# One piece of work of GpSimd and nine of VectorE at other places in a fused LSTM and GRU

## The chip, the cores and the metric

The kernel runs on one core of one Trainium2 chip. The metric is the device time of one execution in microseconds. Besides TensorE (matrix products) the core has VectorE, ScalarE and GpSimd for elementwise work and SyncE (SP), whose queue issues most DMAs. Each engine runs its own list of instructions in order; semaphores hold one engine until another has got so far. In the profile PE is TensorE, DVE is VectorE, ACT is ScalarE and POOL is GpSimd.

## What is computed

An LSTM with residual, and over its output a GRU with residual, both over 128 steps with a batch of 32 and a width of 512, in float32:

```
# x: (32, 128, 512), cond: (32, 512)
def lstm_step(h, c, x_t):                     # h starts as cond, c as 0
    a = x_t @ Wx + b + h @ Wh                 # Wx, Wh: (512, 2048)
    i, f, o, g = sigmoid(a0), sigmoid(a1), sigmoid(a2), tanh(a3)
    c = f * c + i * g
    h = o * tanh(c)
y = x + lstm(x)
def gru_step(h, y_t):                         # h starts as 0, v* = cond @ C* + b*
    z = sigmoid(y_t @ W_z + h @ U_z + vz)
    r = sigmoid(y_t @ W_r + h @ U_r + vr)
    hh = tanh(y_t @ W + (r * h) @ U + vh)
    h = (1 - z) * h + z * hh
out = y + gru(y)
```

## The kernel before

**Ticks.** The two recurrences run side by side: tick t does step t of the LSTM and step s = t - 1 of the GRU. Every engine has a function `tick(t, n, i)`, called for 129 ticks; what stands there is the order of its instructions. q = t % 4 is the place in a group of four steps. A state has 128 partitions (four column blocks by 32 of the batch) and 128 columns.

**Products in parts.** From the first steps on, operands are split into a high and a low part in f16, and a product is three passes: high by high, high by low, low by high. Until tick 8 the GRU's products, and until tick 3 the LSTM's, use the weights as given in float32; then the parts must be there. Of a weight, ScalarE makes the high parts (`w_high`, `u_high`) and VectorE the low ones (`w_low(g, half)`, `u_low(g, half)`, L673: one scalar_tensor_tensor of 128x1024 each, gate g, half of its rows). There are six of w and six of u, spread over ticks 5 to 8 (T_WU_SCALE is 4).

**T.** From tick 28 (FW) on the LSTM's input product is done with seven products of blocks in place of eight (a scheme of Winograd's kind), which wants four differences of blocks of Wx: T1 = b12 - b11, T3 = b22 - b12, T2 = b22 - T1, T4 = b21 - T2, 128x2048 each. In tick 9 (T_AGAIN) SP loads Wx again into `stage`, once the low parts of w and u are made. GpSimd makes the T matrices (`make_t`, L384, two operations of 128x1024 for each, in ticks 11 to 14, T_MADE being 11). Then `t_high(p)` on ScalarE and `t_low(p)` on VectorE split them in 16 quarters, by the tables T_HIGH and T_LOW (ticks 12 to 23).

**One tick.** TensorE: `ps_l<-wh,h2T` (the LSTM's recurrent product), `ps_g<-w,y2T`, `ps_g<-u,g2T` (z and r), the next step's input product, `ps_g<-u,rg2T`. VectorE, in this order, beside what ScalarE does between:

- sums of the gates from PSUM (two instructions, L676), `ig_fc` (L882), the cell (L884, `tg_cell`), a low part of T (`t_low`, if it is due)
- `zr` from PSUM (L676), `h_nat`, `hT`, `rg`, `rgT` (transposes of 32x32 blocks), the high and low part `rg2T` (L670, L673), the low part `h2T`, `keep` (L924)
- work by groups: at q = 0 x is transposed (L705) and its scales are made, at q = 2 the low part `x2T`, at q = 3 the maximum of x (L701)
- `cand` from PSUM, after ScalarE's tanh `zc` (L959) and `g_nat` (L962, the new state, semaphore `g_done`), `gT` (L967), after ScalarE's high part the low part `g2T` (L673)

VectorE's g of its tick t falls in the first microseconds of TensorE's tick t + 1. Here a tick is named by TensorE's `ps_l<-wh,h2T`, which opens it.

GpSimd: `add_out` (oT = y + g, L378, waits for gT), yT (L418, waits for hT), `y_scaled` (L423), the low part `y2T` (L426, waits for ScalarE's high part), and in its ticks 11 to 14 two operations of `make_t` behind it.

Of the kernel before, what the change touches and what calls it, by code (L numbers as in the profile page):

```python
# [5 lines left out]
def lstm_then_gru(nc, x, cond, wx, wh, b0, w_z, u_z, c_z, b_z, w_r, u_r, c_r, b_r, w_h, u_h, c_h, b_h, out):  # L6
# [4 lines left out]
    ALU = mybir.AluOpType  # L11
# [5 lines left out]
    K = D // P  # L17
# [3 lines left out]
    LAG = 1  # L21
# [29 lines left out]
    with ExitStack() as ctx:  # L51
# [104 lines left out]
        again_in = sem("again_in")  # L156
        t_made = sem("t_made")
# [45 lines left out]
        g_done = sem("g_done")  # L203
# [76 lines left out]
            return xs[:, P * n:P * n + P].rearrange("p (m c) -> p m c", m=2)  # L280


        T_AGAIN, T_MADE = 9, 11
        QUARTERS = 4
        T_HIGH = {12: (0,), 13: (1,), 14: (2, 3), 15: (4, 5), 16: (6, 7), 18: (8, 9), 19: (10, 11), 20: (12, 13), 21: (14,), 22: (15,)}
        T_LOW = {13: (0,), 14: (1,), 15: (2,), 16: (3, 4), 17: (5, 6), 18: (7,), 19: (8,), 20: (9, 10), 21: (11, 12), 22: (13, 14), 23: (15,)}
# [65 lines left out]
        @block.gpsimd  # L352
        def _(pool):
            for j in range(J):
                pool.dma_start(h_nat[rows(j), :].rearrange("b (k p) -> b k p", k=K), cond.rearrange("b (k j p) -> j b k p", k=K, j=J)[j]
                               ).then_inc(h0_in, 16)
            for j in range(J):
                pool.dma_start(term0[rows(j), :, :].rearrange("b g (k p) -> b (g k) p", k=K),
                               b0.rearrange("(o n j p) -> j o n p", o=1, n=GL * K, j=J)[j].to_broadcast([B, GL * K, B])
                               ).then_inc(bias0_in, 16)  # L360
            for g, b in enumerate((b_z, b_r, b_h)):
                for j in range(J):
                    pool.dma_start(term1[rows(j), P * g:P * g + P].rearrange("b (k p) -> b k p", k=K),
                                   b.rearrange("(o k j p) -> j o k p", o=1, k=K, j=J)[j].to_broadcast([B, K, B])
                                   ).then_inc(bias1_in, 16)

            for r in range(2):
                pool.sem_inc(out_done[r], 16 * J)

            pool_made = [0]  # L370

            def add_out(s, m, group):

                pool.wait_ge(gT_done, s + 1)
                r, q = m // Q, m % Q
                if q == 0 and (s >= 2 * Q):
                    pool.wait_ge(o_done, group - 1)
                nc.gpsimd.tensor_tensor(oT[:, r, q, :], yT[:, q, :], gT[:, m % 2, :], ALU.add).then_inc(oT_done, 1)  # L378

            def make_t(to, of, less):  # L380
                for k in range(2):
                    if pool_made[0] >= 2:
                        pool.wait_ge(t_made, pool_made[0] - 1)
                    nc.gpsimd.tensor_tensor(to[:, k, :], of[:, k, :], less[:, k, :], ALU.subtract).then_inc(t_made, 1)  # L384
                    pool_made[0] += 1

            def make_s(r, group):

                a11, a12, a21, a22 = blocks(xT[:, r, :])
                s1, s2, s3, s4 = (in_pairs(m) for m in range(4))  # L390
                before = 4 * (group - NG_W)
                pool.wait_ge(xT_done, group + 1)
                if group > NG_W:
                    pool.wait_ge(xs_lo, group - NG_W)
                else:
                    pool.wait_ge(t_split, 4 * QUARTERS)
                nc.gpsimd.tensor_tensor(s1, a21, a22, ALU.add).then_inc(xs_done, 1)
                nc.gpsimd.tensor_tensor(s3, a11, a21, ALU.subtract).then_inc(xs_done, 1)
                pool.wait_ge(xs_done, before + 1)
                nc.gpsimd.tensor_tensor(s2, s1, a11, ALU.subtract).then_inc(xs_done, 1)  # L400
                pool.wait_ge(xs_done, before + 3)
                nc.gpsimd.tensor_tensor(s4, a12, s2, ALU.subtract).then_inc(xs_done, 1)

            def tick(t, n, i):
                q, r = n % Q, n // Q
                group = 2 * i + r
                if t > LAG:
                    m = (n - LAG - 1) % U
                    add_out(t - LAG - 1, m, (t - LAG - 1) // Q)
                if runs_lstm(t):  # L410
                    pool.wait_ge(hT_done, t + 1)
                    if q == 0:
                        pool.wait_ge(xT_done, group + 1)
                    if Q <= t < F + Q:

                        pool.wait_ge(zr_ps, t - Q + 1)
                        pool.wait_ge(oT_done, t - Q + 1)
                    nc.gpsimd.tensor_tensor(yT[:, q, :], xT[:, r, P * q:P * q + P], hT[:, n % 2, :], ALU.add  # L418
                                            ).then_inc(yT_done, 1)
                if F <= t < T:  # L420
                    pool.wait_ge(yT_done, t + 1)
                    pool.wait_ge(scg_done, group + 1)
                    nc.gpsimd.tensor_scalar(y_scaled[:, n % 2, :], yT[:, q, :], a_y(r), None, ALU.mult  # L423
                                            ).then_inc(y_scaled_done, 1)
                    pool.wait_ge(y_hi, t + 1 - F)
                    nc.gpsimd.tensor_tensor(y2T[:, q, LO, :], y_scaled[:, n % 2, :], y2T[:, q, HI, :], ALU.subtract  # L426
                                            ).then_inc(y_lo, 1)
                if t == T_MADE:
                    pool.wait_ge(again_in, 16 * K)
                    make_t(t1, b12, b11)  # L430
                if t == T_MADE + 1:
                    make_t(t3, b22, b12)
                if t == T_MADE + 2:

                    make_t(t2, b22, t1)
                if t == T_MADE + 3:
                    make_t(t4, b21, t2)
                if q == Q - 1 and NG_W <= group + 2 < NG:
                    make_s(r, group + 2)

                if t == T - 1:
                    pool.wait_ge(h_done, T)
                    nc.gpsimd.tensor_tensor(y_nat[:], x_nat[:, r, P * q:P * q + P], h_nat[:], ALU.add).then_inc(y_nat_done, 1)

            ticks(tick)

        @block.scalar
        def _(act):
# [54 lines left out]

            def t_high(p):
                n = p // QUARTERS
                act.wait_ge(t_made, 2 * n + 2)
                if n == N_T2:

                    act.wait_ge(t_split, QUARTERS + QUARTERS // 2)
                if n == N_T4:  # L510
                    act.wait_ge(t_split, 2 * QUARTERS)
                hi_part(quarter(t_parts[n][:, HI], p), quarter(t_whole[n], p), col["a_wx"], t_hi)
# [53 lines left out]
            def tick(t, n, i):  # L566
                s, q, r = t - LAG, n % Q, n // Q
                group = 2 * i + r
                if runs_lstm(t):
# [3 lines left out]
                    nc.scalar.activation(ifo, ifo, ACT.Sigmoid).then_inc(ifo_done, 1)  # L573
                    act.wait_ge(cell_done, t + 2)
                    nc.scalar.activation(tanh_c[:], cell, ACT.Tanh).then_inc(tanh_c_done, 1)  # L575
                if t > T_MADE + 1 and t in T_HIGH:
                    t_high(T_HIGH[t][0])
                if t == T_WH:
                    after_state(t)
# [14 lines left out]
                if (q == 1 and 0 < group < NG_W - 1) or t == 2:  # L594
# [2 lines left out]
                    if t >= 2 * Q:  # L597
                        act.wait_ge(gates_ps, t - 1)
                    nc.scalar.mul(x2T[:, 1 - r, HI, :], xT[:, 1 - r, :], a_x(1 - r)).then_inc(x_hi, 1)
                if t == T_MADE + 1:  # L600
                    t_high(T_HIGH[t][0])
                elif len(T_HIGH.get(t, ())) > 1:
                    t_high(T_HIGH[t][1])
# [22 lines left out]
        def _(dve):  # L626
# [94 lines left out]
            def w_low(g, half):  # L721
                dve.wait_ge(w1_hi, g + 1)
                k = slice(K // HALVES * half, K // HALVES * (half + 1))
                lo_part(w12[:, LO, k, g, :], by_gate(w_raw[g])[:, k], col["a_w"], w12[:, HI, k, g, :]).then_inc(w1_split, 1)
# [24 lines left out]
            def after_state(t):  # L749
# [5 lines left out]
                if t == T_WH:  # L755
# [11 lines left out]
                    dve.wait_ge(cond_ps, 1)  # L767
                    link(nc.vector.tensor_tensor(term1[:], ps_c[:, 0:GG * P], term1[:], ALU.add))

            def after_keep(t):  # L770
                if t == T_WH + 1:
                    wh_low(2, 1)
                if t == T_WU_SCALE:
                    weight_scale(2, 2 * K, GG, "a_w", w1_scale)
                if t == T_WU_SCALE + 1:
                    w_low(0, 0)
                if t == T_WU_SCALE + 2:
                    w_low(1, 1)
                if t == T_WU_SCALE + 3:
                    u_low(0, 0)  # L780
                if t == T_WU_SCALE + 4:
                    u_low(1, 1)

            def after_cand(t):
                if t == T_WH:
# [9 lines left out]
                    w_low(0, 1)  # L795
                    w_low(1, 0)
                if t == T_WU_SCALE + 2:
                    w_low(2, 0)
                    w_low(2, 1)
                if t == T_WU_SCALE + 3:  # L800
                    u_low(0, 1)
                    u_low(1, 0)
                if t == T_WU_SCALE + 4:
                    u_low(2, 0)
                    u_low(2, 1)

            H1, H2 = slice(0, 2 * P), slice(2 * P, 4 * P)

# [38 lines left out]
            def tick(t, n, i):  # L847
# [31 lines left out]
                if lstm:  # L879
# [2 lines left out]
                    nc.vector.tensor_tensor(ig_fc[:], gates[:, 0:2 * P], tg_cell[:], ALU.mult).then_inc(ig_fc_done, 1)  # L882
                    dve.wait_ge(ig_fc_done, t + 1)
                    nc.vector.tensor_tensor(cell, ig_fc[:, 0:P], ig_fc[:, P:2 * P], ALU.add).then_inc(cell_done, 1)  # L884
                if t in T_LOW:
                    t_low(T_LOW[t][-1])
                if t == T_WH:

                    new_state(t, n)
# [366 lines left out]
```

## Time and profile before

| | |
|---|---|
| runs | 1215.18, 1216.85 and 1539.86 us; median 1216.85 |
| profiled execution | 1216.41 us, its span 1214.6 us |
| TensorE (PE) busy | 1174.8 us, 97% of the span |
| VectorE (DVE) | 997.6 us, 82% |
| ScalarE (ACT) | 465.0 us, 38% |
| GpSimd (POOL) | 346.0 us, 28% |
| granted TensorE clock | 0.993 over the span |

The profile is of one execution. Times in its rows are from the span's start. A row of a timeline has the start, the duration, engine, line, operation and tiles; what stands in brackets at the end is the engine's idle time ahead of the row and what ended it. An instruction that is held back by something other than a semaphore shows this as a longer duration.

### The profile page before, as it was taken

The numbers are of one execution on the slowest core, as the hardware profiler recorded it, in microseconds if no ns is written. First come the engines' busy times: TensorE is split into PE (matmuls) and PEld (weight loads), VectorE is DVE, ScalarE is ACT, GpSimd is POOL, SyncE is SP. The second block draws the span as 40 slices with busy tenths as digits, with TensorE's granted clock in tenths as the row PEclk, the third lists the DMA queues.
The fourth block names the chain that finished last, engine by engine and source line by source line (L and its number), as shares of the span: only waits on it lengthen the run. The fifth ranks groups of instructions, "written<-read, shape, count | busy, mean of one in ns | idle before, by whom it ended". The sixth has DMA issues, their size and how long they took to land.

```text
span 1214.6 us, 76116 instructions
## 1 busy us (share of the span) xinstructions
PE 1174.8 (97%) x34774; PEld 864.5 (71%) x34774; DVE 997.6 (82%) x2922; ACT 465.0 (38%) x1119; POOL 346.0 (28%) x628
## 2 busy tenths in 40 slices
PE   5899988999999999999999999999999999999997
PEld 1467654666777777777777877777777777787775
DVE  2768788887888888888888888888888888888876
ACT  5565333443333333333333333333333333333332
POOL 3100254222323323223232323323232232323221
PEclk9899999999999999999999999999999999999999
DMA  9901311101111101111110111111011111101001
GB/s 311 324 10 21 142 20 21 19 5 21 22 22 22 22 8 17 22 22 21 22 22 8 18 22 22 21 22 20 8 20 22 22 22 21 20 7 20 13 13 21
DMA packets 142674, 44.21 MB, mean 36 GB/s; under 512 B 135888, under 2 KB 136144, under 8 KB 140816
## 3 DMA queue, kind: packets, MB, share of 16 engines
q1 hardware_dynamic: 140656, 38.68, 13.3%
q8 instruction: 272, 4.46, 1.5%
q0 software_dynamic: 640, 0.53, 0.2%
q14 instruction: 50, 0.41, 0.1%
q10 hardware_dynamic: 1056, 0.13, 0.1%
HBM read 30.93 MB, written 8.39 MB: 32 GB/s over the span
## 4 chain that ended last, share of the span: by engine, by line
PE 89%; DVE 5%; SPq 3%; DMA 1%; issue 1%; ACT 1%; POOL 0%; DVEq 0%; POOLq 0%
PE ps_g L986 38%; PE ps_l L986 29%; PE ps_l L1049 16%; PE ps_g L995 3%; PE ps_c L1049 3%; SPq L298 2%; DMA o_area<-in_L_cond_C_dram 1%; PE ps_l L995 1%; DVE g_nat L962 1%; DVE zc L959 1%; SPq L302 1%; DVE zr L676 0%; DVE rgT L908 0%; ACT zr L582 0%; DVE rg L906 0%
## 5 line engine op out<-in xcount | busy, mean ns | idle before, releaser
L986 PE MATMUL ps_l<-wh,h2T 128*32 128x512 f16 x5952 | 344.5, 379 | 0.0
L986 PE MATMUL ps_g<-w,y2T 128*32 128x384 f16 x5760 | 255.9, 326 | 0.0
L986 PEld LDWEIGHTS ps_l<-wh,h2T 128*32 128x32 f16 x5952 | 154.9, 97 | 134.2 <-issue 1.3
L418 POOL TENSOR_TENSOR yT<-xT,hT 128x128 f32<-128x128 f32 x128 | 61.8, 483 | 568.0 <-DVE hT L840 568.0
L986 PEld LDWEIGHTS ps_g<-w,y2T 128*32 128x32 f16 x5760 | 159.1, 97 | 87.6
L986 PE MATMUL ps_g<-u,g2T 128*32 128x256 f16 x5760 | 179.1, 273 | 7.5 <-ACT g2T L614 7.5
L986 PEld LDWEIGHTS ps_g<-u,g2T 128*32 128x32 f16 x5760 | 155.1, 97 | 23.9 <-ACT g2T L614 8.0
L676 DVE SCALAR_TENSOR_TENSOR zr<-ps_g,sc,term 128x256 f32<-128x256 f32 x128 | 61.9, 484 | 82.2 <-PE ps_g L986 76.6
L378 POOL TENSOR_TENSOR o_area<-yT,gT 128x128 f32<-128x128 f32 x127 | 58.2, 458 | 218.4 <-DVE gT L967 217.4
L986 PE MATMUL ps_g<-u,rg2T 128*32 128x128 f16 x5760 | 102.5, 219 | 7.0 <-DVE rg2T L670 6.2
L614 ACT ACTIVATE g2T<-gT,sc 128x128 f16<-128x128 f32 x120 | 48.3, 402 | 146.2 <-DVE gT L967 146.2
L986 PEld LDWEIGHTS ps_g<-u,rg2T 128*32 128x32 f16 x5760 | 86.6, 97 | 17.2 <-DVE rg2T L670 10.0
L608 ACT ACTIVATE cand<-cand 128x128 f32<-128x128 f32 x128 | 39.7, 310 | 145.4 <-DVE cand L676 145.2
L582 ACT ACTIVATE zr<-zr 128x256 f32<-128x256 f32 x128 | 53.4, 417 | 108.5 <-DVE zr L676 107.5
L426 POOL TENSOR_TENSOR y2T<-y_scaled,y2T 128x128 f16<-128x128 f32 x120 | 73.1, 610 | 49.6 <-ACT y2T L593 49.6
L676 DVE SCALAR_TENSOR_TENSOR gates<-ps_l,sc,stage 128x128 f32<-128x128 f32 x200 | 87.0, 477 | 0.4
L1049 PE MATMUL ps_l<-stage 128*32 128x256 f16 x2400 | 83.9, 273 | 0.0
L1049 PE MATMUL ps_l<-wx,x2T 128*32 128x256 f16 x2400 | 83.9, 273 | 0.0
L575 ACT ACTIVATE tanh_c<-tg_cell 128x128 f32<-128x128 f32 x128 | 39.7, 310 | 109.1 <-DVE tg_cell L884 109.1
L423 POOL TENSOR_SCALAR y_scaled<-yT,sc 128x128 f32<-128x128 f32 x120 | 77.1, 643 | 11.8
L593 ACT CAST y2T<-y_scaled 128x128 f16<-128x128 f32 x120 | 35.8, 298 | 106.6 <-POOL y_scaled L423 106.6
L673 DVE SCALAR_TENSOR_TENSOR g2T<-gT,sc,g2T 128x128 f16<-128x128 f32 x120 | 42.2, 352 | 40.5 <-ACT g2T L614 38.0
(128 smaller groups left out, 1866.2 us busy)
## 6 DMA issues: line engine op xcount, KB each, us to landing
x_nat<-in_x_dram SPq DMA_DIRECT2D x126, 64.0 KB, 2.7
out_dram<-o_area SPq DMA_DIRECT2D x124, 64.0 KB, 1.9
wh<-in_L_cond_Wx_dram SPq DMA_DIRECT2D x4, 1024.0 KB, 11.7
stage<-in_L_cond_Wx_dram SPq DMA_DIRECT2D x4, 1024.0 KB, 8.6
w<-in_L_cond_Wh_dram SPq DMA_DIRECT2D x3, 1024.0 KB, 20.2
u<-in_L_cond_Wh_dram SPq DMA_DIRECT2D x1, 1024.0 KB, 24.7
stage<-in_L_cond_W_z_dram SPq DMA_DIRECT2D x1, 1024.0 KB, 8.5
stage<-in_L_cond_W_r_dram SPq DMA_DIRECT2D x1, 1024.0 KB, 7.9
```

What stands on the lines that cost most here:

```text
L378: nc.gpsimd.tensor_tensor(oT[:, r, q, :], yT[:, q, :], gT[:, m % 2, :], ALU.add).then_inc(oT_done, 1)
L418: nc.gpsimd.tensor_tensor(yT[:, q, :], xT[:, r, P * q:P * q + P], hT[:, n % 2, :], ALU.add).then_inc(yT_done, 1)
L423: nc.gpsimd.tensor_scalar(y_scaled[:, n % 2, :], yT[:, q, :], a_y(r), None, ALU.mult).then_inc(y_scaled_done, 1)
L426: nc.gpsimd.tensor_tensor(y2T[:, q, LO, :], y_scaled[:, n % 2, :], y2T[:, q, HI, :], ALU.subtract).then_inc(y_lo, 1)
L575: nc.scalar.activation(tanh_c[:], cell, ACT.Tanh).then_inc(tanh_c_done, 1)
L582: nc.scalar.activation(zr[:], zr[:], ACT.Sigmoid).then_inc(zr_done, 1)
L614: nc.scalar.mul(g2T[:, HI, :], gT[:, s % 2, :], a_g(m_next // Q)).then_inc(g_hi, 1)
L673: return nc.vector.scalar_tensor_tensor(lo, value, scale, hi, ALU.mult, ALU.subtract)
L676: return nc.vector.scalar_tensor_tensor(to, ps, scale, term, ALU.mult, ALU.add)
L986: mm = nc.tensor.matmul(bank[B * j:B * j + B, c0:c1].rearrange("p (n c) -> p n c", c=B), still(a, k), moving(b, k, j), start=opens and (a, ...
L995: mm = nc.tensor.matmul(bank[rows(j), c0:c0 + weights.shape[1] // J].rearrange("p (n c) -> p n c", c=B), still[:, B * chunk:B * chunk + B] ...
L1049: mm = nc.tensor.matmul(bank[rows(j), 2 * P * half:2 * P * half + 2 * P].rearrange("p (n c) -> p n c", c=B), operand(a, k), weights(b, k). ...
```

## The change

Two things move. GpSimd's eight operations for T no longer stand in pairs at the end of its ticks 11 to 14 but singly at the start of its ticks 12 to 19, and each waits for `g_done`, that is for the g_nat of VectorE's tick before. ScalarE's `t_high` waits for the half of T that it reads instead of the whole. And in ticks 6 to 8 VectorE makes one or two low parts of w and u right behind the cell (`after_cell`), so that fewer stand behind `keep` or behind `cand`. The core of the diff:

```
-        T_AGAIN, T_MADE = 9, 11
+        T_AGAIN, T_MADE = 9, 12
...
-            def make_t(to, of, less):
-                for k in range(2):
-                    if pool_made[0] >= 2:
-                        pool.wait_ge(t_made, pool_made[0] - 1)
-                    nc.gpsimd.tensor_tensor(to[:, k, :], of[:, k, :], less[:, k, :], ALU.subtract).then_inc(t_made, 1)
-                    pool_made[0] += 1
+            def make_t(n, k):
+                to, of, less = ((t1, b12, b11), (t3, b22, b12), (t2, b22, t1), (t4, b21, t2))[n]
+                if 2 * n + k >= 2:
+                    pool.wait_ge(t_made, 2 * n + k - 1)
+                nc.gpsimd.tensor_tensor(to[:, k, :], of[:, k, :], less[:, k, :], ALU.subtract).then_inc(t_made, 1)
...
             def tick(t, n, i):
                 q, r = n % Q, n // Q
                 group = 2 * i + r
+                if T_MADE <= t < T_MADE + 8:
+                    if t == T_MADE:
+                        pool.wait_ge(again_in, 16 * K)
+                    pool.wait_ge(g_done, t - LAG + 1)
+                    make_t((t - T_MADE) // 2, t % 2)
                 if t > LAG:
                     m = (n - LAG - 1) % U
                     add_out(t - LAG - 1, m, (t - LAG - 1) // Q)
...
-                if t == T_MADE:
-                    pool.wait_ge(again_in, 16 * K)
-                    make_t(t1, b12, b11)
...
-                act.wait_ge(t_made, 2 * n + 2)
+                act.wait_ge(t_made, 2 * n + 1 + p % QUARTERS // 2)
...
+            def after_cell(t):
+                if t == T_WU_SCALE + 2:
+                    w_low(1, 1)
+                if t == T_WU_SCALE + 3:
+                    u_low(0, 0)
+                if t == T_WU_SCALE + 4:
+                    u_low(1, 1)
+                    u_low(2, 0)
+                if t in T_LOW:
+                    t_low(T_LOW[t][-1])
```

On GpSimd, around the start of tick 12, before (stage is T's area, o_area holds oT):

```order
L426 TENSOR_TENSOR y2T<-y_scaled,y2T 128x128
L384 TENSOR_TENSOR stage<-stage 128x1024 x2
L378 TENSOR_TENSOR o_area<-yT,gT 128x128
L418 TENSOR_TENSOR yT<-xT,hT 128x128
L423 TENSOR_SCALAR y_scaled<-yT,sc 128x128
```

and now:

```order
L431 TENSOR_TENSOR y2T<-y_scaled,y2T 128x128
L384 TENSOR_TENSOR stage<-stage 128x1024
L376 TENSOR_TENSOR o_area<-yT,gT 128x128
L423 TENSOR_TENSOR yT<-xT,hT 128x128
L428 TENSOR_SCALAR y_scaled<-yT,sc 128x128
```

One operation of T is left at this place, and it waits for g_done (before: for the reload alone); the other seven follow at the same place of the next seven ticks.

On VectorE, tick 8, from the cell to the transpose of g, before (u is the low part of the GRU's recurrent weights; eleven rows of the chain between are left out):

```order
L884 TENSOR_TENSOR tg_cell<-ig_fc 128x128
L676 SCALAR_TENSOR_TENSOR zr<-ps_g,sc,term 128x256
...
L924 SCALAR_TENSOR_TENSOR keep<-zr,g_nat 128x128
L673 SCALAR_TENSOR_TENSOR u<-stage,cols,u 128x2x512
...
L676 SCALAR_TENSOR_TENSOR cand<-ps_g,sc,term 128x128
L673 SCALAR_TENSOR_TENSOR u<-stage,cols,u 128x2x512 x2
L959 TENSOR_TENSOR zc<-zr,cand 128x128
L962 TENSOR_TENSOR g_nat<-zc,keep 128x128
```

and now:

```order
L885 TENSOR_TENSOR tg_cell<-ig_fc 128x128
L668 SCALAR_TENSOR_TENSOR u<-stage,cols,u 128x2x512 x2
L671 SCALAR_TENSOR_TENSOR zr<-ps_g,sc,term 128x256
...
L924 SCALAR_TENSOR_TENSOR keep<-zr,g_nat 128x128
L668 SCALAR_TENSOR_TENSOR u<-stage,cols,u 128x2x512
...
L671 SCALAR_TENSOR_TENSOR cand<-ps_g,sc,term 128x128
L959 TENSOR_TENSOR zc<-zr,cand 128x128
L962 TENSOR_TENSOR g_nat<-zc,keep 128x128
```

Two low parts moved from behind cand to behind the cell; in ticks 6 and 7 one did. The number of instructions is the same, and TensorE's order is unchanged.

## Rows read from the trace of the kernel before

**Rows 1.** Waits of TensorE: line, awaited; us in total, times, longest.
```profile
PE ps_g L986 <- ACT g2T L614: 7.5, 5, 2.0
PE ps_g L986 <- DVE rg2T L670: 6.2, 9, 1.4
```

**Rows 2.** Busy times by stretch: its length, each engine's busy us, clock.
```profile
157.12:241.08 83.96, 74.39 (x1943) 46.14 (x1935) 71.58 (x176) 32.22 (x78) 35.90 (x41) 1.00 0.09 16
128.03:138.90 10.87, 9.47 (x249) 5.94 (x242) 9.40 (x27) 2.99 (x9) 2.11 (x4) 1.00 0.49 191
```

**Rows 3.** Timeline of TensorE: starts of ticks 10, 12, 14, and tick 9's wait.
```profile
133.80 1.49 PE L986 MATMUL ps_g<-u,g2T 128*32 128x256 f16 x48 [1.05 <-ACT g2T L614]
...
138.90 2.78 PE L986 MATMUL ps_l<-wh,h2T 128*32 128x512 f16 x48
...
157.12 2.78 PE L986 MATMUL ps_l<-wh,h2T 128*32 128x512 f16 x48
...
180.29 2.76 PE L986 MATMUL ps_l<-wh,h2T 128*32 128x512 f16 x48
```

**Rows 4.** Timeline of GpSimd: T's first two operations, one oT, one y2T.
```profile
157.21 4.75 POOL L384 TENSOR_TENSOR stage<-stage 128x1024 f32<-128x1024 f32 x2
...
174.12 0.46 POOL L378 TENSOR_TENSOR o_area<-yT,gT 128x128 f32<-128x128 f32 x1 [0.90 <-DVE gT L967]
...
439.71 0.43 POOL L426 TENSOR_TENSOR y2T<-y_scaled,y2T 128x128 f16<-128x128 f32 x1 [0.41 <-ACT y2T L593]
```

**Rows 5.** Timeline of VectorE: end of its ticks 10 and 11.
```profile
147.69 0.75 DVE L673 SCALAR_TENSOR_TENSOR x2T<-xT,sc,x2T 128x512 f16<-128x512 f32 x1
...
148.78 0.34 DVE L676 SCALAR_TENSOR_TENSOR cand<-ps_g,sc,term 128x128 f32<-128x128 f32 x1
...
149.82 0.29 DVE L962 TENSOR_TENSOR g_nat<-zc,keep 128x128 f32<-128x128 f32 x1
...
156.79 0.68 DVE L701 TENSOR_REDUCE raw<-x_nat 128x1 bf16<-128x512 f32 x1
...
158.11 1.62 DVE L959 TENSOR_TENSOR zc<-zr,cand 128x128 f32<-128x128 f32 x1 [0.38 <-ACT cand L608]
159.77 2.34 DVE L962 TENSOR_TENSOR g_nat<-zc,keep 128x128 f32<-128x128 f32 x1
```

**Rows 6.** Timeline of VectorE: from gT of its tick 12 to cand of 13.
```profile
173.73 0.31 DVE L967 STREAM_TRANSPOSE gT<-g_nat 128x128 f32<-128x128 f32 x1
...
174.85 0.87 DVE L676 SCALAR_TENSOR_TENSOR gates<-ps_l,sc,term 128x128 f32<-128x128 f32 x2
176.31 0.42 DVE L882 TENSOR_TENSOR ig_fc<-gates,tg_cell 128x256 f32<-128x256 f32 x1 [0.59 <-ACT gates L573]
...
176.98 0.74 DVE L673 SCALAR_TENSOR_TENSOR stage<-stage,cols 128x512 f16<-128x512 f32 x1
177.64 0.48 DVE L676 SCALAR_TENSOR_TENSOR zr<-ps_g,sc,term 128x256 f32<-128x256 f32 x1
...
180.12 0.28 DVE L924 SCALAR_TENSOR_TENSOR keep<-zr,g_nat 128x128 f32<-128x128 f32 x1
180.52 0.35 DVE L676 SCALAR_TENSOR_TENSOR cand<-ps_g,sc,term 128x128 f32<-128x128 f32 x1
```

**Rows 7.** Timeline of VectorE at other places: ticks 8, 12, 16 and 41.
```profile
124.78 0.48 DVE L676 SCALAR_TENSOR_TENSOR zr<-ps_g,sc,term 128x256 f32<-128x256 f32 x1 [0.81 <-PE ps_g L995]
...
129.87 2.47 DVE L673 SCALAR_TENSOR_TENSOR u<-stage,cols,u 128x1024 f16<-128x1024 f32 x2
...
168.03 0.71 DVE L705 STREAM_TRANSPOSE xT<-x_nat 128x512 f32<-128x512 f32 x1
...
213.39 0.71 DVE L705 STREAM_TRANSPOSE xT<-x_nat 128x512 f32<-128x512 f32 x1
214.82 0.34 DVE L676 SCALAR_TENSOR_TENSOR cand<-ps_g,sc,term 128x128 f32<-128x128 f32 x1
...
439.72 0.57 DVE L673 SCALAR_TENSOR_TENSOR h2T<-hT,sc,h2T 128x128 f16<-128x128 f32 x1
```

More of the change, by code:

```diff
@@ L368, in _ @@
                 pool.sem_inc(out_done[r], 16 * J)
-            pool_made = [0]
             def add_out(s, m, group):
@@ L427, in tick @@
                                             ).then_inc(y_lo, 1)
-                if t == T_MADE:
-                    pool.wait_ge(again_in, 16 * K)
-                    make_t(t1, b12, b11)
[L431 to L437, printed above, removed]
                 if q == Q - 1 and NG_W <= group + 2 < NG:
@@ L575, in tick @@
                     nc.scalar.activation(tanh_c[:], cell, ACT.Tanh).then_inc(tanh_c_done, 1)
-                if t > T_MADE + 1 and t in T_HIGH:
+                if t > T_MADE and t in T_HIGH:
                     t_high(T_HIGH[t][0])
@@ L599, in tick @@
                     nc.scalar.mul(x2T[:, 1 - r, HI, :], xT[:, 1 - r, :], a_x(1 - r)).then_inc(x_hi, 1)
-                if t == T_MADE + 1:
+                if t == T_MADE:
                     t_high(T_HIGH[t][0])
@@ L777, in after_keep @@
                 if t == T_WU_SCALE + 2:
-                    w_low(1, 1)
+                    w_low(2, 0)
                 if t == T_WU_SCALE + 3:
-                    u_low(0, 0)
+                    u_low(0, 1)
                 if t == T_WU_SCALE + 4:
-                    u_low(1, 1)
+                    u_low(2, 1)
             def after_cand(t):
@@ L797, in after_cand @@
                 if t == T_WU_SCALE + 2:
-                    w_low(2, 0)
                     w_low(2, 1)
                 if t == T_WU_SCALE + 3:
-                    u_low(0, 1)
                     u_low(1, 0)
-                if t == T_WU_SCALE + 4:
-                    u_low(2, 0)
-                    u_low(2, 1)
             H1, H2 = slice(0, 2 * P), slice(2 * P, 4 * P)
@@ L884, in tick @@
                     nc.vector.tensor_tensor(cell, ig_fc[:, 0:P], ig_fc[:, P:2 * P], ALU.add).then_inc(cell_done, 1)
-                if t in T_LOW:
-                    t_low(T_LOW[t][-1])
+                after_cell(t)
                 if t == T_WH:
```

## The prediction

> **What bounds the kernel now.** I read the waits of TensorE first. TensorE is busy for 97% of the span (table above), and of its few waits behind the recurrences the two large ones are 7.5 us for the high half of g2T and 6.2 us for rg2T [rows 1]. The reader is to see that nothing else here can be won by moving work: TensorE's own work is untouched by the change. Then I looked for where these waits lie, with the busy times by stretch. From 157.12 to 241.08 us eight ticks (12 to 19) take 83.96 us; in the tick that starts at 128.03 (tick 9) 10.87 us pass [rows 2]. An undisturbed tick is 9.11 us: ticks 10 and 11 run from 138.90 to 157.12 [rows 3]. So ticks 12 to 19 are 83.96 - 72.88 = 11.08 us over, and tick 9 is 1.76 us over. Their sum, 12.8 us or 1.1% of the span, is the most this change can give if it costs nothing.
>
> Third, the timelines of GpSimd and VectorE say why. Two operations of T take 4.75 us from 157.21 on [rows 4]. Under them VectorE's zc takes 1.62 us and g_nat 2.34 us [rows 5], where a free g_nat takes 0.29. zc ends at 159.73, just as the first of the two T operations is through (157.21 + 2.38 = 159.59), and g_nat ends at 162.11, 0.15 us after the second (161.96). The same shows with short operations: h2T, a scalar_tensor_tensor with two operands in SBUF, starts at 439.72 beside GpSimd's y2T of 439.71 to 440.14 and ends at 440.29 [rows 4, 7]. So a VectorE instruction with two SBUF tensors that comes while GpSimd is reading waits until GpSimd is through, and then ends about 0.15 us later. In tick 9 the cause is another one: two low parts of u (2.47 us) stand between cand and zc [rows 7].
>
> **The change, part 1: where T's operations go.** All eight T operations stay, 2.38 us each. They leave the place of zc and g_nat and now start behind g, one to a tick, in ticks 12 to 19. A wait released by VectorE reaches GpSimd in 0.08 us (gT ends at 174.04, the add starts at 174.12 [rows 4, 6]). With G the end of g_nat, a T operation then lies from G + 0.08 to G + 2.46. What does VectorE want in this time? gT, a transpose with one operand, at once; then the low part of g2T, which is the same instruction as the held h2T with two SBUF operands. I take it as held too: it ends at G + 2.46 + 0.15 = G + 2.61. Behind it in VectorE's order stand the gates sums, the cell, a low part of T, and zr. That is the new wait: what was lost ahead of g is now lost, in smaller pieces, behind it.
>
> Does it reach TensorE? The step from the gates sums to ig_fc is 1.46 us (174.85 to 176.31), to the low part of T 0.67, and to zr 0.66 more; from zr to the next tick's first product is 2.65 (177.64 to 180.29) [rows 3, 6]. Consecutive VectorE rows overlap by 0.08 (the low part of 176.98 ends at 177.72, zr starts at 177.64), so the gates sums start at G + 2.53 and zr at G + 2.53 + 1.46 + 0.67 + 0.66 = G + 5.32. After zr comes keep, 2.48 us on [rows 6], so VectorE is free at zr + 2.70. Then m us of other work precede cand, and cand to the end of g_nat takes 1.33 (148.78 to 150.11 [rows 5]). Here m depends on the tick: 1.43 for turning x and its scales (213.39 to 214.82 [rows 7]), 1.09 for x2T (147.69 to 148.78 [rows 5]), 0.60 for the maximum of x (0.68 less the overlap of 0.08 [rows 5]), and none in the fourth, where cand waits for TensorE and starts 0.23 into its tick (180.52 against 180.29 [rows 3, 6]). One round of this loop is 2.70 + m + 1.33 + 5.32 = 9.35 + m; TensorE's own round is 9.11. So now VectorE sets the tick: 10.78, 9.53, 10.44 and 9.95 us.
>
> Tick by tick: tick 12 has no low part of T behind its cell and follows an early g (156.79 + 0.60 + 1.33 = 158.72), so zr is at 163.38, and the tick keeps its 9.11. Tick 13 starts at 166.23; VectorE is free at 166.08, g ends at 166.08 + 1.43 + 1.33 = 168.84, zr is at 174.16 and tick 14 starts at 176.81: 10.58. Ticks 14 to 19 are 9.53, 10.44, 9.95, 10.78, 9.53 and 10.44. The sum of the eight is 80.36, 7.48 over, where before it was 11.08. **Part 1 gives 3.6 us.** ScalarE's high parts now wait for halves of T, each made in an earlier tick or just behind the g that opens theirs, and the add of oT, pushed behind T, is wanted two ticks later: both are hidden by that, and each would cost what is late at its reader if it weren't.
>
> **Part 2: low parts behind the cell.** In ticks 6 to 8 no low part is saved; each is put at a place where VectorE waits anyway. In tick 8 zr waits 0.81 us for its product [rows 7], and one low part fewer ahead of zc in tick 7 makes the cell 1.2 us earlier still. Two low parts (2.47 - 0.08 = 2.39 us) fit behind the cell but for about 0.3. Their old place ahead of zc is then empty, except that zc now waits some 0.4 to 0.5 for ScalarE's tanh, as in other ticks. So g in front of tick 9's recurrent product is 2.4 - 0.3 - 0.5 = 1.6 us earlier, more than that product's wait of 1.05 [rows 3] and what follows it. I take all of tick 9's 1.76. If the cover were missing (zr of tick 8 later than its rg can bear), the two low parts would cost up to those 0.3 us in tick 8. The reload of wx on SP's queue waits for these low parts and starts earlier too; nothing waits for it now. **Part 2 gives 1.8 us.**
>
> **Sum.** 3.6 + 1.8 = 5.4 us. The profiled execution took 1216.41 (the median shown is 1216.85), so 1216.4 - 5.4 = 1211.0 us.
>
> **The rivals.** First, *g2T is not held* (chance 0.12). Of the held rows most are tensor_tensor; that this very instruction never lay under a T operation before leaves room. Then the gates sums start at G + 1.16 (G lies 0.04 ahead of gT, the step from zc's end to g_nat's start in rows 5, so at 173.69; the sums start at 174.85 [rows 6]), and ig_fc only meets the add of oT that now follows T, some 0.2. The round is 2.70 + m + 1.33 + 3.95 + 0.2 = 8.18 + m, which passes 9.11 only with m = 1.43 (by 0.5) and 1.09 (by 0.16), twice each: 1.3 over. That gives 11.08 - 1.3 + 1.76 = 11.5 us: 1204.9. Against it stands the h2T row.
>
> Second, *the add of oT goes ahead of the held g2T* (chance 0.08). The add, 0.46 us [rows 4], waits on GpSimd behind T; if GpSimd keeps going, g2T ends 0.46 later, in seven ticks fully and in tick 12 by 0.26: 3.5 us. 1214.5. Against it, zc ended between two T operations that stood back to back [rows 4, 5], so VectorE's waiting instruction came first. The Trainium skill, "SBUF — State Buffer", section "Who interferes with whom", says that the pair of ports shared by the two engines goes to whichever issued first, for a whole instruction. By that g2T, issued while T runs, goes ahead of the add and the sum stays at 1211.0; by an add that goes first it is 1214.5. The zc row agrees with the page.
>
> Third, on the other side, *the transpose gT is held as well* (chance 0.05). It starts 0.04 us behind g, so it would end at G + 2.61 instead of G + 0.35; the gates sums would follow 2.26 us later than in rows 6, at G + 3.42 instead of 2.53. 0.89 more in seven ticks and 0.69 in tick 12 are 6.9 us, more than the 5.4 gained: 1217.9, slower than before. It decides from 0.7 us a tick on. Against it: the transpose of x that lay partly under a T operation, at 168.03, took 0.71 us, as the free one at 213.39 [rows 7]. That row reaches under the T operation only with its second half, so it doesn't settle it. By the same section of that page a VectorE instruction with one SBUF input does not contend outside its two-port modes, which gives 1211.0; the row agrees as far as it goes.
>
> That *part 2 does nothing*, since something else holds tick 9, would give 1212.8, inside the range of the likeliest case.
>
> **How the numbers follow.** The likeliest case, g2T held and nothing else, has 0.70; its own range is 1208.5 to 1213.5, from 0.2 us either way in eight ticks and the 1.7 us between the two lower runs in the table. With 0.12, 0.08 and 0.05 for the rivals, 0.05 is left for a wait that I don't see. The range 1204 to 1216 takes in the first two rivals and leaves out the third and the unseen. All these cases lie within 2% of the time before (24 us), which is about what a measurement of this kernel can tell from no change: within 2% 0.97, faster 0.01, slower 0.02 for the unseen.
>
> **What would show it.** In the profile after: zc and g_nat at 0.29 in ticks 11 to 14 (right if so); eight single T operations of about 2.4 us, each 0.08 behind g; g2T's low part near 1.8 us in eight ticks, ending 0.15 behind T; gT at 0.31; zr at G + 5.3; ticks 12 to 19 summing to about 80 us, with TensorE's waits on rg2T, not on g2T; tick 9 at 9.1 us. A g2T row of 0.35 with T beside it would make the prediction wrong on the good side, a gT row of 2 us on the bad one.

## The result, and the profile after

The changed kernel takes 1212.5 us (median; 1211.03 to 1214.41) where the kernel before takes 1215.98 in the same comparison. The ratio is 0.9976, its interval 0.9968 to 0.9985: a real gain of about 3.5 us, and within 2%. The forecast was 1211.0, with a range of 1204 to 1216. The profiled execution took 1213.73 us, its span 1211.9.

Busy times by stretch in the kernel after: start and end of the stretch, its length, the busy time of TensorE, its weight loads, VectorE, ScalarE and GpSimd (with instructions), the granted clock, the share of the DMA engines and GB/s. The stretches are tick 9, tick 10 and ticks 12 to 19.

```profile
128.60:137.85 9.25, 9.25 (x249) 5.96 (x242) 7.39 (x25) 2.99 (x9) 2.42 (x4) 1.00 0.81 318
137.85:148.94 11.09, 9.30 (x253) 6.84 (x245) 5.99 (x20) 3.58 (x9) 2.18 (x5) 1.00 0.29 120
158.06:238.51 80.45, 74.37 (x1945) 49.39 (x1936) 68.81 (x175) 31.85 (x78) 36.00 (x40) 1.00 0.09 15
```

Against [rows 2], ticks 12 to 19 went from 83.96 to 80.45 us (3.51 less) and tick 9 from 10.87 to 9.25 (1.62 less). But tick 10, an undisturbed 9.11 before, now takes 11.09: 1.98 more. Together that is -3.15. The two profiled executions differ by 1216.41 - 1213.73 = 2.7, the medians by 3.5. Most of what the profiled pair lacks lies ahead of tick 9, which starts at 128.03 us before and at 128.60 after; that start varies from one execution to the next, from 125.6 to 128.7 in traces of the experiments that do the same work up to there.

The waits of TensorE after (line, awaited; us in total, times, longest) name the new one:

```profile
PE ps_g L986 <- DVE rg2T L665: 8.8, 11, 1.4
...
PE ps_g L986 <- issue: 2.2, 2, 1.8
```

The waits on g2T of [rows 1] are gone, those on rg2T grew from 6.2 to 8.8, and 2.2 us (before: 0.5) have "issue" as their releaser, which is time in which TensorE waited for nothing that the profile shows. The longer of the two waits lies in tick 10, as TensorE's timeline shows:

```profile
137.85 2.78 PE L986 MATMUL ps_l<-wh,h2T 128*32 128x512 f16 x48
140.44 1.00 PE L986 MATMUL ps_g<-w,y2T 128*32 128x384 f16 x19
143.22 1.46 PE L986 MATMUL ps_g<-w,y2T 128*32 128x384 f16 x29 [1.79 <-issue]
```

TensorE stops for 1.79 us in the middle of a product, after 19 of its 48 matmuls.

VectorE's timeline from zc on, one round of the loop that the prediction worked out:

```profile
169.32 0.29 DVE L959 TENSOR_TENSOR zc<-zr,cand 128x128 f32<-128x128 f32 x1 [0.38 <-ACT cand L603]
169.64 0.29 DVE L962 TENSOR_TENSOR g_nat<-zc,keep 128x128 f32<-128x128 f32 x1
169.97 0.31 DVE L967 STREAM_TRANSPOSE gT<-g_nat 128x128 f32<-128x128 f32 x1
170.82 1.71 DVE L668 SCALAR_TENSOR_TENSOR g2T<-gT,sc,g2T 128x128 f16<-128x128 f32 x1 [0.54 <-ACT g2T L609]
172.46 0.86 DVE L671 SCALAR_TENSOR_TENSOR gates<-ps_l,sc,term 128x128 f32<-128x128 f32 x2
173.91 0.43 DVE L883 TENSOR_TENSOR ig_fc<-gates,tg_cell 128x256 f32<-128x256 f32 x1 [0.59 <-ACT gates L568]
...
175.24 0.48 DVE L671 SCALAR_TENSOR_TENSOR zr<-ps_g,sc,term 128x256 f32<-128x256 f32 x1
```

and GpSimd's beside it:

```profile
170.01 2.37 POOL L384 TENSOR_TENSOR stage<-stage 128x1024 f32<-128x1024 f32 x1 [2.29 <-DVE g_nat L962]
172.34 0.51 POOL L376 TENSOR_TENSOR o_area<-yT,gT 128x128 f32<-128x128 f32 x1
```

G, the end of g_nat, is 169.93. T starts at G + 0.08 and ends at 172.38; g2T's low part ends at 172.53, 0.15 later; the gates sums start at G + 2.53 and zr at G + 5.31. zc, g_nat and gT are free. Over ticks 12 to 19 the eight g2T rows have a mean of 1773 ns, where gT has 312.

### The profile page after: what moved, and what is told of

Same layout as the page of the kernel before. It is cut to its first block, busy times and chain, and to the rows that moved or that the text cites. A ratio compares the mean times of both kernels' runs of the same rounds, so it can differ in the third digit from the quotient of the medians.

```text
span 1211.9 us, 76123 instructions
## 1 busy us (share of the span) xinstructions
PE 1174.7 (97%) x34774; PEld 868.1 (72%) x34774; DVE 995.2 (82%) x2922; ACT 464.9 (38%) x1119; POOL 346.8 (29%) x628
## 3 DMA queue, kind: packets, MB, share of 16 engines
q8 instruction: 272, 4.46, 1.5%
## 4 chain that ended last, share of the span: by engine, by line
PE 87%; DVE 4%; SPq 3%; issue 2%; DMA 1%; ACT 1%; POOL 1%; DVEq 0%; POOLq 0%
PE ps_g L986 37%; PE ps_l L986 28%; PE ps_l L1049 16%; PE ps_g L995 3%; PE ps_c L1049 3%; SPq L298 2%; DMA o_area<-in_L_cond_C_dram 1%; PE ps_l L995 1%; SPq L302 1%; DVE zr L671 0%; DVE gates L671 0%; POOL stage L384 0%; ACT zr L577 0%; DVE rgT L908 0%; DVE rg L906 0%
## 5 line engine op out<-in xcount | busy, mean ns | idle before, releaser
L986 PEld LDWEIGHTS ps_g<-u,rg2T 128*32 128x32 f16 x5760 | 86.7, 96 | 20.2 <-DVE rg2T L665 14.2
L668 DVE SCALAR_TENSOR_TENSOR g2T<-gT,sc,g2T 128x128 f16<-128x128 f32 x120 | 53.5, 446 | 40.6 <-ACT g2T L609 38.0
## 6 DMA issues: line engine op xcount, KB each, us to landing
wh<-in_L_cond_Wx_dram SPq DMA_DIRECT2D x4, 1024.0 KB, 11.3
```

The lines of the kernel that those rows point to most:

```text
L668: return nc.vector.scalar_tensor_tensor(lo, value, scale, hi, ALU.mult, ALU.subtract)
L986: mm = nc.tensor.matmul(bank[B * j:B * j + B, c0:c1].rearrange("p (n c) -> p n c", c=B), still(a, k), moving(b, k, j), start=opens and (a, ...
```

## The experiments

A theory had been formed from these two traces: (a) GpSimd's T operation holds g2T's low part because both read from SBUF, the memory in which the tiles lie, and that alone lengthens ticks 12 to 19; (b) part 2 gains tick 9 and gives it back in tick 10, because the reload of wx now starts 0.64 us into tick 9 (before: 4.41) and meets the fetch of TensorE's instructions, which also come by DMA. The rivals: the loss in tick 10 comes from part 1 or from elsewhere, and T's operations cost something else than port time.

### Each part alone

Part 1 alone: `after_cell` is undone, the low parts stand where they stood before.

```
...
-                after_cell(t)
+                if t in T_LOW:
+                    t_low(T_LOW[t][-1])
```

> Only T's operations move; the low parts of w and u stay at their old places. Theory (g2T is held under each T operation; the changed kernel gives part of its gain back in tick 10 because the reload of wx starts earlier and TensorE runs out of instructions there): ticks 12 to 19 sum to 80.4 us as in the changed kernel, tick 9 is back at 10.9 us, the reload starts near 132.4 us, tick 10 is 9.1 us with no wait of TensorE put down to issue; 3.6 us less than before, ratio 0.997. Rival (the wait in tick 10 has to do with T's new places, or comes by chance): it shows here too, and the time is only some 1.7 us under before.

Part 2 alone: T's operations stand in pairs in GpSimd's ticks 11 to 14 again, and `t_high` waits for the whole T. (Of the nine low parts in ticks 6 to 8 that the title counts, seven change their places; the last of tick 6 and of tick 7 stay.)

```
-        T_AGAIN, T_MADE = 9, 12
+        T_AGAIN, T_MADE = 9, 11
...
```

> Only the low parts of w and u move; T stays in pairs in ticks 11 to 14. Theory: tick 9 is 9.2 us, the reload starts near 129.2 us as in the changed kernel, TensorE has a wait put down to issue of about 1.8 us in tick 10, ticks 12 to 19 stay at 84 us, and the time is that of before within 0.5 us (1.6 gained, 1.9 lost): ratio 1.000. Rival (the wait in tick 10 is not tied to the earlier reload): tick 10 is 9.1 us and the time is 1.6 us under before, ratio 0.9987.

Part 1 alone: ratio 0.9969 (0.9959 to 0.9979). Part 2 alone: 1.0005 (0.9996 to 1.0014). Busy times by stretch of part 1 alone, ticks 9, 10 and 12 to 19:

```profile
128.85:139.73 10.88, 9.47 (x249) 5.93 (x242) 9.40 (x27) 2.99 (x9) 2.12 (x4) 1.00 0.51 188
139.73:148.84 9.11, 9.11 (x256) 6.34 (x248) 6.12 (x20) 3.58 (x9) 2.29 (x5) 1.00 0.59 244
157.95:238.31 80.36, 74.24 (x1944) 46.85 (x1936) 68.72 (x175) 31.86 (x78) 35.85 (x40) 1.00 0.09 15
```

and of part 2 alone, ticks 9 and 10:

```profile
127.50:136.90 9.40, 9.29 (x249) 6.04 (x242) 7.43 (x25) 3.14 (x9) 2.50 (x5) 1.00 0.82 315
136.90:147.86 10.96, 9.31 (x255) 6.88 (x246) 5.97 (x19) 3.42 (x9) 2.10 (x5) 1.00 0.30 120
```

So the whole measured gain is part 1's. Part 2 shortens tick 9 by 1.5 us and lengthens tick 10 by 1.9, with the same stop of TensorE (1.65 us, on "issue"), whether part 1 is there or not.

### What T's operations cost, and why

No T at all (T's area keeps what it held, GpSimd only raises the semaphore):

```
-                nc.gpsimd.tensor_tensor(to[:, k, :], of[:, k, :], less[:, k, :], ALU.subtract).then_inc(t_made, 1)
+                pool.sem_inc(t_made, 1)
```

> The changed kernel without T's eight operations: the semaphore is raised in their place, so T keeps the raw blocks of wx and the rest of the work is the same. Theory (all that ticks 12 to 19 are over comes from T's operations): g2T's low part at 0.35 us, ticks 12 to 19 sum to 72.9 us; 7.5 us under the changed kernel, a span near 1204.4. Rival (the low parts of T or the new waits of ScalarE carry part of it): more than 74 us remain.

A single run of 1203.92 us; ticks 12 to 19 take 72.93, eight undisturbed ticks. All of the 7.5 us by which these ticks of the changed kernel exceed that comes from T's operations. Tick 10 keeps its 1.79 us, so T has no part in that.

Then, is it the reading? First a fill of T's area in place of the subtraction:

```
-                nc.gpsimd.tensor_tensor(to[:, k, :], of[:, k, :], less[:, k, :], ALU.subtract).then_inc(t_made, 1)
+                nc.gpsimd.memset(to[:, k, :], 0.0).then_inc(t_made, 1)
```

> The changed kernel with each T operation replaced by a fill of the same 128x1024 area with zeros, so GpSimd writes there and reads nothing. Theory (the reading of GpSimd holds VectorE's second operand, as the Trainium skill, SBUF - State Buffer, Who interferes with whom, says of an instruction with two SBUF inputs): g2T's low part stays at 0.35 us even where the fill lies beside it, ticks 12 to 19 near 73 us. Rival (any work of GpSimd on SBUF holds it): g2T ends 0.15 us behind the fill wherever that lasts longer than 0.8 us. If the fill is shorter than 0.8 us, the run tells nothing on this.

A single run of 1206.74, ticks 12 to 19 at 72.93 and g2T free. It decided nothing: the fill takes only 0.95 us, and was nearly through (160.99) when g2T started (160.74). So the fill was put later, to wait for gT:

```
-                    pool.wait_ge(g_done, t - LAG + 1)
+                    pool.wait_ge(gT_done, t - LAG)
```

> As the run with the fill (zeros in T's place, so T is left out), but the fill waits for gT instead of g, so that it lies from G + 0.43 to about G + 1.38, right over g2T's low part, which is due at G + 0.8. Theory (a GpSimd instruction that only writes doesn't hold VectorE): g2T's low part takes 0.35 us in all eight ticks. Rival (any work of GpSimd on SBUF holds it): about 0.7 us, ending 0.15 us behind the fill.

and, as a control, a subtraction as short as the fill (384 of 1024 columns) at the same place:

```
-                nc.gpsimd.tensor_tensor(to[:, k, :], of[:, k, :], less[:, k, :], ALU.subtract).then_inc(t_made, 1)
+                c = slice(0, 384)
+                nc.gpsimd.tensor_tensor(to[:, k, c], of[:, k, c], less[:, k, c], ALU.subtract).then_inc(t_made, 1)
```

> The control for the fill: at the same place (behind gT) a subtraction of T, but of 384 columns alone, so most of T is left as raw blocks; it lasts about 1.0 us like the fill, and reads two operands. Theory: g2T's low part ends 0.15 us behind it, taking about 0.75 us, in all eight ticks. Rival (length and place don't matter, or reading doesn't): 0.35 us.

Timelines of GpSimd and of VectorE with the later fill:

```profile
159.16 0.95 POOL L384 MEMSET stage<- 128x1024 f32 x1 [1.94 <-DVE gT L967]
```
```profile
159.51 0.35 DVE L668 SCALAR_TENSOR_TENSOR g2T<-gT,sc,g2T 128x128 f16<-128x128 f32 x1 [0.47 <-ACT g2T L609]
```

and with the short subtraction:

```profile
160.35 1.00 POOL L385 TENSOR_TENSOR stage<-stage 128x384 f32<-128x384 f32 x1 [1.96 <-DVE gT L968]
```
```profile
160.67 0.82 DVE L669 SCALAR_TENSOR_TENSOR g2T<-gT,sc,g2T 128x128 f16<-128x128 f32 x1 [0.47 <-ACT g2T L610]
```

Under the fill, which covers it whole, g2T takes its free 0.35. Under a subtraction of about the same length, placed alike, it takes 0.82 and ends at 161.49, 0.14 after the subtraction (161.35). Over the eight ticks the means are 351 and 751 ns. GpSimd's reading holds it, not its writing. The Trainium skill, "SBUF — State Buffer", section "Who interferes with whom", says the same: a VectorE instruction with two SBUF inputs contends with a GpSimd instruction that reads SBUF and not with one that only writes it. The two runs agree.

### Shorter holds, and another place

Each T operation cut in two of 512 columns (ScalarE's `t_high(p)` then waits for `p + 1`):

```
...
-                    pool.wait_ge(t_made, 2 * n + k - 1)
-                nc.gpsimd.tensor_tensor(to[:, k, :], of[:, k, :], less[:, k, :], ALU.subtract).then_inc(t_made, 1)
+                    pool.wait_ge(t_made, 2 * (2 * n + k) - 2)
+                for c in (slice(0, N2 // 2), slice(N2 // 2, N2)):
+                    nc.gpsimd.tensor_tensor(to[:, k, c], of[:, k, c], less[:, k, c], ALU.subtract).then_inc(t_made, 1)
...
```

> The changed kernel with each T operation cut into two of 128x512, back to back at the same place. Theory (the low part of g2T waits for one GpSimd operation, and gets through between two): g2T's low part takes about 0.6 us instead of 1.78, ends 0.15 us behind the first half, the round of VectorE is 8.4 + m, and ticks 12 to 19 sum to about 74.5 us instead of 80.4: 5 to 6 us under the changed kernel, near 1207, ratio to before 0.993. Rival (GpSimd keeps the ports over operations that stand back to back): g2T takes 1.8 us as before, and the time is that of the changed kernel or above it.

Ratio 0.9918 (0.9904 to 0.9932), 1205.87 us. The timelines show g2T let in between the halves:

```profile
158.43 0.76 DVE L669 SCALAR_TENSOR_TENSOR g2T<-gT,sc,g2T 128x128 f16<-128x128 f32 x1 [0.47 <-ACT g2T L610]
```
```profile
157.76 2.57 POOL L385 TENSOR_TENSOR stage<-stage 128x512 f32<-128x512 f32 x2 [1.62 <-DVE g_nat L963]
```
```profile
155.90:230.29 74.39, 73.52 (x1943) 49.87 (x1935) 61.69 (x176) 31.93 (x78) 38.11 (x49) 1.00 0.10 17
```

The first row is VectorE's, the second GpSimd's, the third ticks 12 to 19. g2T ends at 159.19, 0.15 after the first half (159.04), while GpSimd goes on to 160.33, and the eight ticks fall from 80.45 to 74.39. That is 6.1 of the 7.5 us that part 1 had left; tick 10's stop stays (1.52).

T behind g2T instead of behind g_nat:

```
-                    pool.wait_ge(g_done, t - LAG + 1)
+                    pool.wait_ge(g_lo, t - F)
```

> The changed kernel, but each T operation waits for g2T's low part (g_lo) instead of g, so it starts about 1.2 us later. Theory (whatever of VectorE has two operands in SBUF and is due while T runs is held): g2T's low part is back at 0.35 us, ig_fc is held instead and takes about 1.4 us, the cell is some 1.0 us late instead of 1.4; ticks 12 to 19 sum to about 78 us, 2.5 us under the changed kernel, near 1210. Rival (g2T was late for a reason of its own, such as the semaphore order behind g): ig_fc stays at 0.43 us, ticks 12 to 19 go down to about 74 us, near 1206.

Ratio 0.9966 (0.9952 to 0.998). By VectorE's groups over ticks 12 to 19 (busy us in total, then the mean ns of one) the hold only moves on:

```profile
L668 DVE SCALAR_TENSOR_TENSOR g2T<-gT,sc,g2T 128x128 f16<-128x128 f32 x8 | 2.8, 351 | 3.9 <-ACT g2T L609 3.9
...
L883 DVE TENSOR_TENSOR ig_fc<-gates,tg_cell 128x256 f32<-128x256 f32 x8 | 9.0, 1129 | 2.4 <-ACT gates L568 2.4
...
L885 DVE TENSOR_TENSOR tg_cell<-ig_fc 128x128 f32<-128x128 f32 x8 | 3.2, 396 | 0.3
```

ig_fc (two SBUF inputs) took 426 ns in the changed kernel and tg_cell 293. Ticks 12 to 19 take 79.3, not the 78 expected: a miss by half of the gain I had counted on.

### The reload and TensorE's instructions

The reload one tick later (it waits for the next candidate product):

```
-                    sp.wait_ge(cand_ps, F - 1)
+                    sp.wait_ge(cand_ps, F)
```

> The changed kernel, but the reload of wx waits for one product more (cand_ps at F instead of F - 1), so that it starts at the end of tick 9, near 138 us, and still lands before T in tick 12. Theory: TensorE's wait in tick 10 is gone, ticks 9 and 10 take 9.2 and 9.1 us, the time is 1.9 us under the changed kernel: near 1210.6, ratio to before 0.9957. It may meet another fetch of instructions in ticks 11 or 12, then as much is lost there. Rival (the wait is not due to the reload): the wait stays in tick 10 and the time is that of the changed kernel, 1212.5.

The reload in the middle of tick 9, about where it started before:

```
+                    sp.wait_ge(tg_sum, F + 2)
```

> The changed kernel with the reload of wx held until the gates sums of tick 9 (tg_sum), so that it starts near 4.7 us into tick 9, about where it starts by itself in the kernel before and in the run with part 1 alone. Theory (the loss in tick 10 hangs on where the reload starts against the fetches of instructions): no wait of TensorE put down to issue in ticks 9 to 12, ticks 9 and 10 at 9.2 and 9.1 us, ticks 12 to 19 at 80.4; 1.9 us under the changed kernel, ratio to before 0.996. Rival (with the low parts behind the cell a loss of that size comes in any case): a wait of 1 us or more stays in ticks 9 to 12.

Busy times by stretch with the reload one tick later, ticks 9, 10 and 11:

```profile
126.01:135.25 9.24, 9.24 (x248) 5.96 (x241) 7.39 (x25) 2.99 (x9) 2.42 (x4) 1.00 0.02 4
135.25:144.36 9.11, 9.11 (x255) 6.31 (x247) 6.12 (x20) 3.58 (x9) 2.29 (x5) 1.00 0.86 335
144.36:154.08 9.72, 9.32 (x256) 6.71 (x248) 7.22 (x23) 2.97 (x8) 2.46 (x5) 1.00 0.49 156
```

With it tick 10 is back at 9.11; tick 11 has a stop of 0.40 us in its place. The loss falls from 1.98 to 0.6. With the reload in the middle of tick 9, at 4.78 into it, I had expected no stop, as before; there is one of 1.09, at another place of tick 10 (10.40). So the start within the tick is not the rule. As whole times the two, 0.9962 (0.9948 to 0.9975) and 0.9958 (0.9944 to 0.9971), overlap with the changed kernel's own interval: it is the ticks that tell them apart.

The halves were run with both: with the middle reload 0.9921 (0.9908 to 0.9935), and a stop of 0.56 in tick 10 where none had been expected; with the late one 0.9913 (0.9899 to 0.9926), 1204.76 us, and a stop of 0.67 in tick 11.

> The same start of the reload with T in halves. Theory: ticks 9 to 11 take 9.2, 9.1 and 9.1 us with no wait put down to issue, ticks 12 to 19 sum to 74.4 us; 1.9 us under the halves with the early reload and some 0.7 under those with the late one: near 1204, ratio to before 0.990 to 0.991. Rival: a wait in tick 10 or 11 stays, and the time is that of the late reload or above, 1204.8 to 1206.

> Both remedies together: T in halves, and the reload of wx behind one product more. Theory: the two gains add up, since they lie in different ticks: ticks 9 and 10 at 9.2 and 9.1 to 9.6 us, ticks 12 to 19 at 74.3 us as with the halves alone; 1.4 us under the halves alone, near 1204.5, ratio to before 0.991. Rival (the reload, which now ends later, collides with the next fetch or comes too late for T in tick 12): the loss in tick 10 turns up in tick 11 or 12, and the time is that of the halves alone, 1205.9.

The halves with the late reload are the fastest of the kernels that leave nothing out, 11 us or 0.9% under the kernel before, but no better than the halves alone by the intervals.

Why 4.78 into the tick stops TensorE and 4.41 did not can be read from the instruction fetches. Two rows of the page after, on two DMA queues (packets, MB, share):

```profile
q8 instruction: 272, 4.46, 1.5%
...
q14 instruction: 50, 0.41, 0.1%
```

The page counts 34774 matmuls and as many weight loads, 69548 in all, of 76123 instructions. 4.46 MB over 69548 is 64 bytes each, 0.41 MB over the other 6575 is 62: q8 carries TensorE's instructions, 256 to a packet (4.46 MB over 272), and a tick of some 500 takes about two packets. That TensorE stops for want of them is shown by the place of the stops. Here are the busy times from the start of the span to the stop in tick 10 or 11, after, with the reload in the middle and with the reload late; the number in brackets behind TensorE's busy time is that of the matmuls so far:

```profile
0.00:143.20 143.20, 120.62 (x2645) 74.90 (x2646) 95.45 (x238) 77.64 (x108) 25.23 (x47) 0.95 0.51 171
0.00:144.60 144.60, 125.00 (x2773) 78.50 (x2774) 98.94 (x249) 78.79 (x111) 27.21 (x50) 0.96 0.51 169
0.00:148.90 148.90, 129.98 (x2901) 82.07 (x2901) 101.93 (x258) 80.26 (x115) 27.75 (x51) 0.97 0.49 165
```

The three counts are 128 matmuls apart, which with their weight loads are 256 instructions, one packet. In all twelve traces that stop in tick 10 or 11, the stop comes behind 2645, 2773 or 2901 matmuls, so always at one place in a packet. That is where TensorE has used up what was fetched.

When it comes to that place, and when the packet that it lacks is on its way, can be counted from the issue of the reload (of the first of its four DMAs). Of the q8 packets around it one starts ahead of the issue and two behind it; the second of these is the one that TensorE lacks (us; the last row has four traces, of T behind g2T, of no T and of the two fills):

| kernel | reload, into tick 9 | last packet, ahead of the issue | first packet, behind it | second packet | TensorE at that place | goes on | stop |
|---|---|---|---|---|---|---|---|
| before | 4.41 | 2.2 | 7.0 | 11.6 | 14.9 | | none |
| part 1 alone | 4.41 | 2.2 | 6.4 | 11.6 | 14.9 | | none |
| reload late | 9.47 | 2.5 | 5.3 | 11.2 | 13.1 | 13.5 | 0.40 |
| halves, middle | 4.77 | 2.7 | 5.5 | 11.4 | 13.3 | 13.8 | 0.56 |
| halves, late | 9.48 | 2.6 | 5.8 | 11.5 | 13.1 | 13.8 | 0.67 |
| reload middle | 4.78 | 2.5 | 4.9 | 11.7 | 13.1 | 14.2 | 1.09 |
| halves | 0.64 | 3.5 | 4.2 | 11.3 | 12.2 | 13.7 | 1.52 |
| part 2 alone | 0.64 | 3.4 | 5.2 | 11.7 | 12.3 | 14.0 | 1.65 |
| after | 0.64 | 3.7 | 4.2 | 11.6 | 12.2 | 14.0 | 1.79 |
| short subtraction | 0.65 | 2.8 | 4.9 | 11.5 | 12.2 | 14.0 | 1.79 |
| the other four | 0.64 to 0.66 | 3.4 to 3.8 | 4.4 to 4.6 | 11.5 to 11.7 | 12.2 | 14.0 | 1.79 |

Away from the reload (after, from 152.4 to 257 us) the 21 packets are 3.6 to 6.6 us apart, 5.2 in the mean, about two to a tick. Around it in the same trace the two gaps take 7.8 and 7.4. In all fourteen traces the second packet starts 11.2 to 11.7 us behind the issue of the reload, wherever the reload stands, and the last of the reload's own packets start at 12.8 to 13.3. Where TensorE has stopped, it goes on 2.3 to 2.5 us after the start of that packet. So the length of the stop is what TensorE comes too early: it comes at 12.2 or 12.3 with the reload at the start of tick 9, at 13.1 to 13.3 with the reload in the middle or late, and at 14.9 in the first two rows, which do not stop.

Between 4.41 and 4.78, then, it is mostly not the start of the reload that differs but tick 9: in the first two rows it is some 1.6 us longer, so TensorE comes to the end of its packet that much later. With the reload of the first row 0.37 later it would come at an estimated 14.9 - 0.4 = 14.5, still behind the 13.5 to 14.2 at which it can go on. So by these rows the time that part 2 wins in tick 9 is itself what lets TensorE run dry, and the earlier reload adds to it. The length of the stop does not follow how long ahead of the reload the last packet came: with the short subtraction that is 2.8 us, with the halves and the middle reload 2.7, and the stops are 1.79 and 0.56.

These are readings of fourteen traces and of runs that moved the reload, not a run in which the fetch alone was changed. Which resource the reload and the fetch share stays open.

## Why the prediction was right, and where it wasn't

- **Part 1** was right in mechanism and size: 3.60 us forecast, 3.51 in the changed kernel and 83.96 - 80.36 = 3.60 alone. g2T is held and ends 0.15 behind T, zr comes at G + 5.31 (forecast 5.32), and VectorE's loop sets the tick: ticks 13 to 19 took 10.71, 9.54, 10.43, 9.92, 10.75, 9.54 and 10.43, each within 0.13 of its forecast.
- **Part 2** was right in tick 9 (1.62 of 1.76) and wrong in what it is worth. The step that failed is "The reload of wx on SP's queue waits for these low parts and starts earlier too; nothing waits for it now." Nothing waits for what it loads; but TensorE's instructions come by DMA too, the reload delays them, and with a shorter tick 9 and an earlier reload TensorE has used up what was fetched 12.2 us behind the issue of the reload instead of 14.9. The term of 1.8 us was 0: tick 10 lost 1.98, and part 2 alone measures 1.0005 (0.9996 to 1.0014).
- **The sum**: 3.6 + 0 from the 1216.4 of the profiled execution is 1212.8, and 1212.5 was measured. This is the number of the rival in which part 2 does nothing, though not its reason: tick 9 was won, and lost again a tick later. That the time still fell into the range of the likeliest case, 1208.5 to 1213.5, says nothing for part 2: that range holds the sum with its 1.8 us and without it.
- **The rivals of part 1** are out. g2T is held (1.77, not 0.35), the add of oT does not go ahead of it (g2T ends at 172.53, the add at 172.85), and gT is not held (0.31, wholly under T). T, which began first, held g2T until its own end. By the Trainium skill, "SBUF — State Buffer", section "Who interferes with whom", whichever of the two engines issues first has the shared ports for its whole instruction; these rows agree. The halves show the use of this, since the waiting g2T got in between two T operations that stood back to back.

## What to carry to other kernels

In these traces a long GpSimd operation that reads SBUF held a VectorE instruction with two SBUF inputs until it was through, so moving it mostly chose which instruction was held; cutting it in two let the held one in between, and that was worth 6 us in ticks 12 to 19, more than the 3.5 of the move itself. When an edit lets a large DMA start earlier, or shortens the work beside it, ask what else travels by DMA in that time, TensorE's instructions among it, even where nothing waits for the data. A gain in one tick is booked only when the next tick has been looked at.

## What was not expected of the hardware

Beside a load of 4 MB three packets of TensorE's instructions lay 15.2 us from first to last (after), where two mean gaps elsewhere are 10.4, and TensorE stopped for up to 1.79 us in the middle of a product; matmuls that had been fetched ran beside it undisturbed (9.25 of tick 9's 9.25 us at 318 GB/s). A GpSimd fill of 128x1024 took 0.95 us and held nothing, where a subtraction of 128x1024 took 2.37 and held g2T.
